# Decoder layer on eight cores: self attention's sums move to ScalarE's exponentials, all turned copies to VectorE, and the front is reordered

### What is the reference?

```python
x = x + attn(layernorm(x))            # 32 query heads, 8 key/value heads, head size 16, rope, causal; per core 128 rows x 512
x = x + xattn(layernorm(x), ctx)      # 32 heads of 128, 4 key/value heads, 128 context + 128 latent keys
x = x + ffn(layernorm(x))             # squared relu 512->1024->512, plus a latent path scaled by the top-2 gate logits; layernorm

# attn
q = x @ Wq.T; k = x @ Wk.T; v = x @ Wv.T          # split into heads
q = q * cos + rotate_half(q) * sin                # the same for k
scores = einsum('bhgtd,bhkd->bhgtk', qg, k) / sqrt(DH)
scores = where(causal, scores, finfo.min)
attn = softmax(scores, axis=-1)
ctx = einsum('bhgtk,bhkd->bhgtd', attn, v)
out = ctx.reshape(b, t, E) @ Wo.T
```

### What was edited?

VectorE copies all eight turned heads instead of three. Its sums are left to one head, j = 3; for the other seven ScalarE's exponentials accumulate the sum. VectorE's copies alternate between the two PSUM banks. In the front, GpSimd splits the context ahead of its part of the queries' rotation instead of behind it, and TensorE makes three of the four pieces of the third query product, and turns the second queries, ahead of the first scores; the fourth piece follows the second scores.

```diff
--- before.py
+++ after.py
@@ -43,7 +43,8 @@
 PACKS = ((0, 1, 2, 3), (4, 5, 6, 7))
 PT_BUFS = 5
 
-DVE_TURNED = (1, 3, 5)
+DVE_TURNED = (0, 1, 2, 3, 4, 5, 6, 7)
+DVE_SUMS = (3,)
 
 
 
@@ -368,6 +369,10 @@
 
             HD = SD // 2
 
+            gp.wait_ge(ld_ctx, 16)
+            gp.tensor_copy(cTh[:], cT[:]).then_inc(g_cth, 1)
+            gp.wait_ge(g_cth, 1)
+            gp.tensor_tensor(cTl[:], cT[:], f32(cTh[:]), ALU.subtract).then_inc(g_ctx, 1)
 
             q3, b3, r3 = (t[:, 2 * P:3 * P].rearrange("p (h d) -> p h d", d=SD) for t in (rope_a, rope_b, q_rot))
             gp.wait_ge(a_q1, 1)
@@ -380,10 +385,6 @@
                              ALU.mult).then_inc(g_rope, 1)
             gp.wait_ge(g_rope, 3)
             gp.tensor_tensor(r3, q3, b3, ALU.add).then_inc(g_qrot, 1)
-            gp.wait_ge(ld_ctx, 16)
-            gp.tensor_copy(cTh[:], cT[:]).then_inc(g_cth, 1)
-            gp.wait_ge(g_cth, 1)
-            gp.tensor_tensor(cTl[:], cT[:], f32(cTh[:]), ALU.subtract).then_inc(g_ctx, 1)
 
             for c, t in EARLY_POOL[0]:
                 weight_hi(c, t)
@@ -538,16 +539,17 @@
             pe.wait_ge(v_qrot, 1)
             turn_self_queries(0)
             pe.wait_ge(ld_sq[2], 16)
-            self_queries(2, (0, 1))
-
-            pe.wait_ge(a_Kbd, 1)
+            self_queries(2, (0, 1, 2))
+
             pe.wait_ge(a_QTs, 1)
-            self_scores((0, 1, 2, 3), (0,))
             pe.wait_ge(v_qrot, 2)
             turn_self_queries(1)
-            self_queries(2, (2, 3))
+
+            pe.wait_ge(a_Kbd, 1)
+            self_scores((0, 1, 2, 3), (0,))
             pe.wait_ge(a_QTs, 2)
             self_scores((0, 1, 2, 3), (1,))
+            self_queries(2, (3,))
             pe.wait_ge(ld_sq[3], 16)
             self_queries(3)
 
@@ -888,13 +890,14 @@
                 if j >= 4:
 
                     act.wait_ge(pe_sPT, j - 3)
-                    act.wait_ge(v_ssum, j - 3)
+                    if j - 4 in DVE_SUMS:
+                        act.wait_ge(v_ssum, len([i for i in DVE_SUMS if i <= j - 4]))
                 for c in range(SG):
                     h = SG * head_row(j) + c
 
                     op = act.activation(s_p[:, j % 4, c, :], bank[SCORES[j % 4]][:, c * P:(c + 1) * P], ACT.Exp,
                                         bias=s_nb[:, h:h + 1], scale=1.0,
-                                        accum_out=s_sum[:, h:h + 1] if j == SKV - 1 else None)
+                                        accum_out=s_sum[:, h:h + 1] if j not in DVE_SUMS else None)
                 op.then_inc(a_sexp, 1)
 
             self_probs(0)
@@ -1116,14 +1119,14 @@
             for j in range(SKV):
                 if j + 2 < SKV:
                     self_max(j + 2)
-                if j < SKV - 1:
+                if j in DVE_SUMS:
                     self_sum(j)
                 if j == 0:
                     dve.wait_ge(pe_sqT, 4)
                     dve.tensor_copy(QTs[:, 2:4, :], bank[0][:, KEYS:].rearrange("p (k n) -> p k n", n=P)).then_inc(v_QTs, 1)
                 if j == SKV - 2:
 
-                    dve.wait_ge(v_ssum, SKV - 1)
+                    dve.wait_ge(v_ssum, len(DVE_SUMS))
                     dve.wait_ge(a_sexp, SKV)
                     dve.reciprocal(s_rec[:], s_sum[:])
                     dve.drain()
@@ -1135,7 +1138,7 @@
                     if j >= PT_BUFS:
 
                         dve.wait_ge(pe_spv, 1)
-                    dve.tensor_copy(s_PT[:, j % PT_BUFS, :], bank[5][:]).then_inc(v_sPT, 1)
+                    dve.tensor_copy(s_PT[:, j % PT_BUFS, :], bank[6 - j % 2][:]).then_inc(v_sPT, 1)
 
             dve.wait_ge(a_srec, 1)
             dve.wait_ge(pe_spv, len(PACKS))
```

### What did one profiled run look like?

The page is one execution under the profiler, slowest core; times in us unless marked ns, Lnnn a source line. Parts: engine busy times, 40 slices in busy tenths (PEclk is TensorE's granted clock), DMA queues, the critical chain, the costliest instruction groups (busy, mean ns, idle before and its releaser), DMA issues.

```text
span 146.2 us, 2379 instructions; the slowest of 8 cores (145.7 to 146.2 us)
## 1 busy us (share of the span) xinstructions
PE 139.0 (95%) x810; PEld 114.3 (78%) x810; DVE 108.8 (74%) x209; ACT 105.9 (72%) x258; POOL 84.6 (58%) x84
## 2 busy tenths in 40 slices
PE   7899999999999999999999999999999999999960
PEld 5586865588888888887888888888888787879960
DVE  0524999496944857999898797788888987895433
ACT  4112899793758698899998998899999871877200
POOL 3200999994069496424763636715656683999401
PEclk9999999999999999999999999999999999999999
DMA  4899999996252799990982955929529790000002
GB/s 140 119 392 376 305 343 352 219 184 232 87 195 92 217 276 269 316 361 2 260 305 90 278 220 209 280 89 272 238 87 256 265 374 25 4 0 0 0 0 72
DMA packets 5339, 28.50 MB, mean 195 GB/s; under 512 B 592, under 2 KB 848, under 8 KB 2384
## 3 DMA queue, kind: packets, MB, share of 16 engines
q1 hardware_dynamic: 5328, 28.36, 61.5%
HBM read 28.10 MB, written 0.26 MB: 194 GB/s over the span
## 4 chain that ended last, share of the span: by engine, by line
PE 89%; DVE 7%; ACT 1%; issue 1%; DVEq 0%
PE bank L443 15%; PE bank L448 15%; PE bank L444 15%; PE bank L431 9%; PE bank L702 4%; PE bank L462 3%; PE bank L712 3%; PE bank L688 2%; PE bank L687 2%; PE bank L708 2%; PE bank L691 2%; PE bank L623 2%; PE bank L709 2%; PE bank L519 2%; PE bank L503 2%; PE bank L574 1%
## 5 line engine op out<-in xcount | busy, mean ns | idle before, releaser
L366 POOL TENSOR_TENSOR lo_w<-raw,hi_w 128x512 fp32r<-128x512 f32 (+1 forms) x53 | 70.9, 1360 | 36.2 <-DVE lo_w L1026 26.6
L852 ACT ACTIVATE hi_w<-raw 128x512 fp32r<-128x512 f32 (+1 forms) x84 | 47.2, 638 | 0.0
L1026 DVE TENSOR_TENSOR lo_w<-raw,hi_w 128x512 fp32r<-128x512 f32 x39 | 30.0, 806 | 0.0
L443 PE MATMUL bank<-hi_w,xTh 128*128 128x512 f32 (+1 forms) x52 | 20.9, 404 | 0.2 <-ACT xTh L852 0.2
L444 PE MATMUL bank<-lo_w,xTh 128*128 128x512 f32 (+1 forms) x52 | 19.9, 384 | 0.0
L448 PE MATMUL bank<-hi_w,xTl 128*128 128x512 f32 (+1 forms) x52 | 18.3, 386 | 0.0
L959 ACT ACTIVATE x_p<-bank,x_nb 128x256 f32<-128x256 f32 x32 | 14.8, 475 | 2.3 <-DVE x_nb L1187 2.2
L1187 DVE TENSOR_REDUCE x_nb<-bank 128x2 f32<-128x512 f32 x16 | 11.0, 689 | 6.2 <-PE bank L691 6.1
L443 PE MATMUL bank<-hi_w,OTh 128*128 128x512 f32 (+1 forms) x36 | 13.8, 387 | 0.0
L1026 DVE TENSOR_TENSOR PTl<-bank,PTh 128x512 fp32r<-128x512 f32 x16 | 10.7, 686 | 4.0 <-ACT PTh L852 3.8
L444 PE MATMUL bank<-lo_w,OTh 128*128 128x512 f32 (+1 forms) x36 | 13.1, 370 | 0.0
(11 more groups left out here) (154 smaller groups left out, 295.1 us busy)
## 6 DMA issues: line engine op xcount, KB each, us to landing
raw<-w_q_dram SPq DMA_DIRECT2D x8, 1024.0 KB, 11.6
raw<-w_o_dram SPq DMA_DIRECT2D x8, 1024.0 KB, 9.9
raw<-w_up_dram SPq DMA_DIRECT2D x2, 1024.0 KB, 8.2
raw<-w_dn_dram SPq DMA_DIRECT2D x2, 1024.0 KB, 9.2
raw<-w_sq_dram SPq DMA_DIRECT2D x4, 256.0 KB, 7.3
raw<-w_xk_dram SPq DMA_DIRECT2D x1, 1024.0 KB, 10.1
raw<-w_xv_dram SPq DMA_DIRECT2D x1, 1024.0 KB, 12.7
raw<-w_so_dram SPq DMA_DIRECT2D x1, 1024.0 KB, 15.2
```

The source lines that it names most:

```text
L366: gp.tensor_tensor(lo_w[s][:, tile(c, t)], raw[s][:, tile(c, t)], f32(hi_w[s][:, tile(c, t)]), ALU.subtract).then_inc(g_wlo, 1)
L443: pe.matmul(dst, l, hi_w[s][:, cols], start=start and n == 0, stop=False)
L852: return act.activation(dst, src, ACT.Copy, scale=scale)
L1026: return dve.tensor_tensor(dst, src, f32(hi_part), ALU.subtract)
```

### What were the times without the change?

| | us |
|---|---|
| median of three executions (lowest 148.09, highest 164.91) | 148.43 |
| the profiled execution's own time | 147.97 |
| its span on the slowest core | 146.2 |
| TensorE busy, of the span | 139.0 (95%) |
| VectorE busy | 108.8 (74%) |
| ScalarE busy | 105.9 (72%) |
| GpSimd busy | 84.6 (58%) |
| DMA, over the span | 28.50 MB, 195 GB/s |
| between 14 and 20 us: VectorE, ScalarE busy of 6.00 | 5.42, 4.93 |
| between 20 and 26 us: VectorE, ScalarE busy of 6.00 | 6.00, 5.88 |
| ScalarE's copies of turned probabilities | 5 x 0.628 |
| the context: DMA issued at 4.0, landed after | 7.9 |

### What happened to the run time?

New time over old: 1.0116, so slower.

The changed kernel took 150.01 us (median of six executions, 149.34 to 150.48), the kernel before 148.37 us in the same comparison; the ratio is 1.0116, with a 95% interval of 1.0094 to 1.0137. It is 1.6 us slower. The profiled execution took 149.83 us; its spans by core are 147.0 to 147.8 us, against 145.7 to 146.2 us before. (Disturbed executions are left out of the ratio.)

What follows compares the result with a forecast made beforehand. The prediction took full VectorE and ScalarE to bound the stage between about 12 and 30 us; 0.8 + 0.7 - 0.3 = +1.2 us, about 1.1 reaching the end, gave 148.4 + 1.1 = 149.5 us, between 148.0 and 150.4.

Steps and rivals of the forecast that it cites:

- VectorE and ScalarE, not matmuls, set the stage's pace, and a shift of its end reaches the end of the kernel: Between about 12 and 30 us VectorE and ScalarE are full; TensorE runs back to back behind, so shifts arrive nearly whole.
- The last two copies cost 0.8 us: At self attention's end, both copies follow the reciprocals on VectorE, so value products begin at 28.9 instead of 28.10 us.
- Copies put ahead of maxima delay the last exponential by 0.7 us: In self attention's heads, VectorE's next maximum stands behind a copy that waits for exponentials and the turn: +0.7 us.
- the new front order gives 0.3 us: In the front, one or two matmuls of 0.15 us leave the place ahead of the second scores: -0.3 us.
- Splitting the context earlier on GpSimd meets no waiting matmul, 0 us: In the front, GpSimd's earlier splitting of the context was claimed to hold up no matmul: 0 us.
- The sum, +1.2 us at the stage, 149.5 us: Stage terms 0.8 + 0.7 - 0.3 give +1.2 us; about 1.1 should reach the end, from 148.4 to 149.5 us.

### Why was the prediction right in the sum and wrong in one of its steps?

The main cause: the change made self attention longer in three places that lie one behind the other, and the path carries all of it. `s_rep`, VectorE's copy that spreads the reciprocals, was held up behind a GpSimd subtraction, which the new front order had moved under it (0.62 us more than before, 1.11 against 0.49; with GpSimd made to wait for this copy, it took 0.43 us and the stage 0.69 us less). The last two copies of turned probabilities stood behind it on VectorE while ScalarE idled (0.60 us; with these two given back to ScalarE the stage took 0.61 us less). And the heads ran slower (the last exponential came 0.56 us later after the first maximum). Less 0.18 us between the last exponential and the reciprocal, these make the 1.60 us by which the stage, from the first maximum to the last value product, grew on six of eight cores (14.62 to 16.22 us). The first maximum started 0.43 us earlier. What is left, about 1.2 us, is the growth of the typical core's span (median 145.9 to 147.15 us). The slowest core of the profiled execution, whose context landed late, adds the rest: its span is 147.8 us, against 146.2 us for the slowest before. That a late context makes the slowest core in the other executions too was not shown.

Point by point:

- **VectorE and ScalarE, not matmuls, set the stage's pace, and a shift of its end reaches the end of the kernel.** Right. From the last value product to the end every core takes 117 us in both kernels, within 0.3 us, and so did the two cores at nearly full clock (0.994 and 0.999) of the changed kernel with the context split behind the rotation again.
- **The last two copies cost 0.8 us, because they stand behind the reciprocals.** The mechanism was right, the size a little high. With the two copies given back to ScalarE the stage took 0.61 us less. The forecast let the value products wait for 2 x 0.68 us behind `s_rep`, but six of the eight weight loads, and the matmuls with them, could start behind the first of the two copies, and only the last head's had to follow the second.
- **Copies put ahead of maxima delay the last exponential by 0.7 us, the new front order gives 0.3 us.** Near enough: 0.56 us later after the first maximum in the changed kernel, and 0.57 us where only self attention's shares were changed and the front left as before, so it is theirs. The first maximum came 0.43 us sooner, in one execution of each kernel; where only one of the two parts of the change was made it started at 14.16 us with the new front and at 14.46 us with the old one, so the size of this gain is uncertain. How much of the 0.56 us is the accumulating exponentials and how much the wait for maxima wasn't separated.
- **Splitting the context earlier on GpSimd meets no waiting matmul, 0 us.** This step failed. It asked only who waits for GpSimd's results, not what GpSimd does while others work. The forecast also took over `s_rep`'s 0.49 us from the kernel before. With nothing but GpSimd made to wait for `s_rep`, that copy took 0.43 us instead of 1.1 to 1.6, and the stage 0.69 us less. With the front order alone, and self attention as before, it took 1.37 to 1.45 us and the stage 1.00 us more. With the context split behind the rotation again it took 0.64 to 0.68 us, and the stage 0.46 us less. And a matmul did wait: where the context's DMA landed late, GpSimd's rotation ended late and held up the turn of the third queries on TensorE. The last exponential then came 0.94 us later on one core of the changed kernel and 0.97 us on one core of the kernel with both repairs (GpSimd waiting for `s_rep`, ScalarE copying the last two heads); with the context behind the rotation all eight cores agreed within 0.03 us.
- **The sum, +1.2 us at the stage, 149.5 us.** The time was 150.01 us. The range held, and that the sum came so near was luck: on the typical core the last value product ended 1.60 - 0.43 = 1.17 us later than before, but the copies came out 0.2 us lower, the pace 0.14 us lower, the front's gain 0.13 us higher and the step from the last exponential to the reciprocal 0.18 us shorter, and these together hid the missing collision of 0.62 us. The late core, also missing, would account for most of what the slowest core's span grew beyond that (147.8 against 146.2 us, 1.6 us).

The traces show how long `s_rep` waits. Whatever GpSimd instruction was under way when it started or began up to 0.04 us later, a cast or a subtraction, it ended 0.28 to 0.29 us behind the end of that instruction, on all 47 cores of the eight traces (before, changed and the six others) where it took more than 0.43 us. So its time is what was left of GpSimd's instruction plus 0.28 us: 1.11 us with 0.83 left, 1.59 us with 1.31 left, and 0.49 us with 0.21 left in the kernel before. The Trainium skill has this collision as a rule. "SBUF — State Buffer", under "SBUF: two separate sides" and "Who interferes with whom", says that VectorE and GpSimd share one pair of SBUF ports under an exclusive lock, that a VectorE copy in a two-port mode takes it, that the one issued first holds it for its whole instruction, and that the other blocks. By this rule `s_rep` should end shortly behind the subtraction and not be slowed in proportion; the trace agrees: the subtraction ended at 27.58 us and the copy at 27.86 us. Where the copy started 0.05 us ahead it took its undisturbed 0.43 us and the subtraction 1.52 us instead of 1.28. On two cores the copy's row started 0.03 us ahead and the copy waited all the same (1.59 and 1.61 us), so for such near ties the rows don't show which was issued first. The rule also says that a VectorE operation with at most one SBUF input outside these modes doesn't contend; the copies out of PSUM, at 0.68 us in both kernels beside a busy GpSimd, agree.

### What carries over to other kernels?

Before moving work on an engine off the critical path, look at what it will then run beside: a GpSimd operation of 1.28 us that slid under a 0.43 us VectorE copy from SBUF to SBUF cost 0.69 us on the path, though nobody waited for GpSimd. When copies are moved from a full engine to another, leave the last ones, behind the final reduction, on the engine that is idle there. And put no wait for a DMA ahead of work that was ready without it: it cost next to nothing on most cores and nearly 1 us of the stage on one core of the changed kernel, which was its slowest, the one that counts.

### What did the runs show of the hardware that was not expected?

- The same copy `s_rep` (128 x 512, float32, SBUF to SBUF) took 0.43 us with GpSimd idle, 0.48 to 0.68 us when it started under one of GpSimd's casts of 0.6 us, and 1.1 to 1.6 us under a subtraction of 1.28 us; each time it ended 0.28 us behind the end of the GpSimd instruction. GpSimd's next instruction was held up in turn: the subtraction behind it took 1.46 us instead of 1.28, a cast 0.80 instead of 0.61.
- An accumulating exponential of 128 columns costs little: they start 0.34 us apart against 0.29 us without the sum, although the accumulator read of 0.22 us has a row of its own. The read overlaps the next exponential.
- The moment a 256 KB load lands differs between cores by over 2 us in one execution: GpSimd could begin on the context between 11.53 and 14.25 us in the kernel with both repairs, and on these two cores the load had been issued at the same 4.0 us and landed 7.5 and 10.2 us later.
